# Cross attention 3 of a Perceiver kernel: leaky maximum as one activation with sum on ScalarE, scaling of the logarithms on Pool, one table set for the loop

**Profile.** The page is one execution under the profiler, slowest core; times in us unless marked ns, Lnnn a source line. Parts: engine busy times, 40 slices in busy tenths (PEclk is TensorE's granted clock), DMA queues, the critical chain, the costliest instruction groups (busy, mean ns, idle before and its releaser), DMA issues.

```text
span 2343.4 us, 36521 instructions
## 1 busy us (share of the span) xinstructions
PE 2017.7 (86%) x13415; PEld 1185.4 (51%) x13415; DVE 1447.3 (62%) x3518; ACT 1161.7 (50%) x2481; POOL 555.7 (24%) x849
## 2 busy tenths in 40 slices
PE   5999999998985899999998889988876877856776
PEld 2545554444553545554454655475555665624343
DVE  2577667784766377667784655412658994764462
ACT  2466666665433366566675611421527881613131
POOL 3132222213611322122200500000413441512030
PEclk8999999999987999999999989999988999978988
DMA  7455445560021655445541013520031322001100
GB/s 171 92 134 124 111 105 132 116 162 1 1 72 44 108 127 127 107 116 136 122 69 58 18 50 104 160 90 14 1 104 58 100 73 77 2 13 41 44 2 13
DMA packets 122546, 187.25 MB, mean 80 GB/s; under 512 B 22632, under 2 KB 70304, under 8 KB 122016
## 3 DMA queue, kind: packets, MB, share of 16 engines
q1 hardware_dynamic: 122368, 184.92, 31.8%
HBM read 131.86 MB, written 2.13 MB: 57 GB/s over the span
## 4 chain that ended last, share of the span: by engine, by line
PE 68%; DVE 16%; ACT 5%; SPq 4%; issue 2%; POOL 2%; DMA 2%; ACTq 0%; DVEq 0%; POOLq 0%
PE PS L712 9%; PE PS L694 9%; PE PS L663 8%; PE PS L310 7%; PE PS L318 6%; PE PS L630 5%; PE PS L618 4%; DVE WK L2108 3%; SPq L995 3%; PE PS L1637 2%; PE PS L1662 2%; PE PS L415 2%; PE PS L463 2%; PE PS L442 2%; ACT WK L514 2%
## 5 line engine op out<-in xcount | busy, mean ns | idle before, releaser
L768 DVE TENSOR_REDUCE WK<-PS 128x1 f32<-128x1024 f32 x512 | 609.2, 1221 | 310.4 <-PE PS L663 308.3
L874 ACT ACTIVATE WK<-PS 128x512 f32<-128x512 f32 x1024 | 542.0, 600 | 197.2 <-PE PS L694 191.2
L694 PE MATMUL PS<-WK 100*128 100x256 bf16 x2048 | 322.9, 275 | 7.1 <-ACT WK L874 6.4
L663 PE MATMUL PS<-WK 100*128 100x512 bf16 x1024 | 304.9, 381 | 8.7 <-DVE WK L768 3.7
L694 PEld LDWEIGHTS PS<-WK 100*128 100x128 bf16 x2048 | 166.8, 98 | 215.4 <-ACT WK L874 74.7
L712 PE MATMUL PS<-WK 128*32 128x256 f32 x3072 | 207.0, 386 | 0.0
L514 ACT ACTIVATE WK<-PS,WK 128x256 f32<-128x256 f32 (+1 forms) x320 | 140.6, 451 | 74.6 <-DVE WK L482 44.5
L540 POOL TENSOR_TENSOR WK<-WK 128x128 f32<-128x128 f32 (+1 forms) x128 | 65.0, 508 | 370.4 <-DVE WK L500 308.1
L936 POOL TENSOR_SCALAR WK<-WK 128x2 bf16<-128x2 f32 x64 | 12.5, 195 | 570.5 <-DVE WK L774 373.1
L712 PEld LDWEIGHTS PS<-WK 128*32 128x32 f32 x3072 | 80.6, 109 | 112.4 <-issue 78.0
L310 PE MATMUL PS<-HT,WB 128*128 128x512 f32 x248 | 120.8, 646 | 5.6 <-DVE HT L302 1.9
(11 more groups left out here) (334 smaller groups left out, 3303.9 us busy)
## 6 DMA issues: line engine op xcount, KB each, us to landing
WK<-WK SPq DMA_DIRECT2D x768, 64.0 KB
WB<-in_ctxT SPq DMA_DIRECT2D x78, 512.0 KB, 4.8
WK<-in_ctxT SPq DMA_DIRECT2D x40, 512.0 KB, 3.7
WA<-in_ctxT SPq DMA_DIRECT2D x26, 512.0 KB, 4.7
WK<-in_ctx SPq DMA_DIRECT2D x8, 1024.0 KB, 5.6
WK<-in_ctx SPq DMA_DIRECT2D x16, 512.0 KB, 3.9
WK<-scratch_q SPq DMA_DIRECT2D x12, 256.0 KB, 8.3
WB<-in_L3f_qkv SPq DMA_DIRECT2D x2, 1536.0 KB, 6.6
```

The costliest lines, as they stand in the source:

```text
L663: x = pe.e.matmul(b.ap[:, u, :], QS[0:100, h, bb * 256 + q * 128:bb * 256 + (q + 1) * 128], KS[s % 4][0:100, c * 1024 + u * 512:c * 1024 + ...
L694: x = pe.e.matmul(b.ap[:, j * 256:j * 256 + 256], KS[s % 4][0:100, kt * 128:(kt + 1) * 128], QS[0:100, h, bb * 256:bb * 256 + 256], start= ...
L768: dv.e.tensor_reduce(mt[:, n:n + 1], tile["R", L, s, n].rearrange("p a b -> p (a b)"), AX, ALU.max).then_inc(*dv.at("R", L, s, n))
L874: ac.e.activation(PR[n % NPR], tile["S", L, s, i], ACT.Exp).then_inc(*ac.at("E", L, s, i))
```

**Old kernel.**

- time, median of 3 runs: 2343.68 us (2337.89 to 2343.77)
- profiled execution: 2344.69 us, span 2343.4 us, granted TensorE clock 0.935
- busy over the whole span: PE 2017.7 us, DVE 1447.3, ACT 1161.7, POOL 555.7
- busy from 1763 to 1937 us, 174 us of the loop: PE 130.40 us, DVE 167.31, ACT 143.81, POOL 73.07; clock 0.93
- one window in the steady loop: 10.31 us (the scaling at L2137 starts at 1857.16 and at 1867.47 us)
- ScalarE's two table loads in a window: 1.28 us each, ahead of the logarithm (L2196) and of the exponential (L2204)

**Task.**

```python
def _focus(x, focusing_factor):
    x = jnp.abs(jnp.where(x >= 0, x, LEAKY_SLOPE * x)) + EPS      # slope 0.01, EPS 1e-6
    nrm = x.mean(axis=-1, keepdims=True)
    return jax.nn.softmax(jnp.log(x) * focusing_factor, axis=-1) * nrm

q = _focus(q @ Wq.T, focusing_factor)
k = _focus(k @ Wk.T, focusing_factor)
v = v @ Wv.T
qh, kh, vh = (_to_heads(q), _to_heads(k), _to_heads(v))           # 16 heads of 16
qh = _topk_sparsify(qh)                                           # the 11 largest of 16 stay
kh = _topk_sparsify(kh)
k_mean = kh.mean(axis=1)
z_inv = jnp.einsum('bnd,bd->bn', qh, k_mean) + EPS
kv = jnp.einsum('bnc,bnd->bcd', kh / sqrt_l, vh / sqrt_l)
y = jnp.einsum('bnc,bcd->bnd', qh, kv) / z_inv[..., None]
return y.transpose(0, 2, 1, 3).reshape(b, n, d) @ Wp.T
```

**Modification.** The leaky maximum becomes one ScalarE activation straight from PSUM, a parametric ReLU with slope -0.01, for each of the four tiles of a window, which also writes the row sum; the copy on ScalarE and the maximum on VectorE go away. The scaling by minus the focusing factor moves from VectorE to Pool, ahead of Pool's subtraction for the window before. In place of loading the logarithm's table ahead of the loop, one table set that holds logarithm, exponential and others is loaded there.

```diff
@@ -1912,7 +1912,8 @@
                 ac.wait_ge(pe, "r2f", t)
                 ac.e.activation(RR[:, t, :], tile["r2f", t][:, 0:256], ACT.Sigmoid).then_inc(*ac.at("r2f", t))
             end(ac, "l2f")
-            ln_act("ln3x", ACT.Ln)
+            ln_act("ln3x")
+            ac.e.preload_act_table_set("natural_log_exp_and_others")
 
         def l2f_pool():
             end(po, "l2f")
@@ -2007,7 +2008,7 @@
                         pe.wait_ge(d_ct3[(w - 1) % 3], w)
                     for i in range(NB):
                         if i % 2 == 0:
-                            b = take(ring, ("p3", u, i // 2), (dv, "f3", u, i // 2))
+                            b = take(ring, ("p3", u, i // 2), (ac, "f3", u, i // 2))
                             settle(b)
                         for k in range(2):
                             lhs = CT3[(w - 1) % 3] if w else HT
@@ -2085,23 +2086,12 @@
             after(dv, "l2f")
             dv.wait_ge(d_l3x)
             for u in range(NU + 3):
-                if u < NU:
-                    ax, sv = AX3[u % 3], ST3[u % 5]
-                    if unit[u] == 0:
-                        turn_dve("h3x", 0)
-                    for j in range(NB):
-                        dv.wait_ge(ac, "c3", u, j // 2)
-                        dv.wait_ge(pe, "p3", u, j // 2 * 2 + 1)
-                        if u >= 5:
-                            dv.wait_ge(po, "ec3", u - 5)
-                        dv.e.scalar_tensor_tensor(out=ax[:, j, :], in0=ax[:, j, :], scalar=1.0,
-                                                  in1=tile["p3", u, j // 2][:, (j % 2) * 256:(j % 2) * 256 + 256],
-                                                  op0=ALU.mult, op1=ALU.max, accum_out=sv[:, j:j + 1]).then_inc(*dv.at())
-                        dv.mark("f3", u, j // 2)
+                if u < NU and unit[u] == 0:
+                    turn_dve("h3x", 0)
                 v = u - 1
                 if 0 <= v < NU:
                     m8, n3 = M83[v % 2], AX3[v % 3].rearrange("p a (h c) -> p (a h) c", c=16)
-                    dv.wait_ge(dv, "n3", v)
+                    dv.wait_ge(po, "n3", v)
                     if v >= 2:
                         dv.wait_ge(po, "d3", v - 2)
                     for g in range(64):
@@ -2132,10 +2122,7 @@
                                                   in1=EC3[v % 4][:, 2 * j:2 * j + 2, :].rearrange("p a b -> p (a b)"),
                                                   op0=ALU.is_gt, op1=ALU.mult).then_inc(*dv.at("y3k", v, j))
                 if u < NU:
-                    axf = AX3[u % 3].rearrange("p a b -> p (a b)")
-                    dv.wait_ge(ac, "ln3", u)
-                    dv.e.tensor_scalar(axf, axf, ff, -1.0, ALU.mult, ALU.mult).then_inc(*dv.at("n3", u))
-                    dv.wait_ge(dv)
+                    dv.wait_ge(po, "n3", u)
                     dv.e.tensor_reduce(ST3[u % 5][:, 4:8], AX3[u % 3], AX, ALU.min).then_inc(*dv.at("l3", u))
             for f in range(2):
                 dv.wait_ge(pe, "qht", f, 3)
@@ -2173,12 +2160,15 @@
                 if u < NU:
                     if unit[u] == 0:
                         turn_act("h3x", 1)
-                    for j in range(2):
-                        ac.wait_ge(pe, "p3", u, 2 * j + 1)
+                    for j in range(NB):
+                        ac.wait_ge(pe, "p3", u, j // 2 * 2 + 1)
                         if u >= 3:
                             ac.wait_ge(po, "d3", u - 3)
-                        ac.e.activation(AX3[u % 3][:, 2 * j:2 * j + 2, :].rearrange("p a b -> p (a b)"), tile["p3", u, j],
-                                        ACT.Copy, scale=-0.01).then_inc(*ac.at("c3", u, j))
+                        if u >= 5:
+                            ac.wait_ge(po, "ec3", u - 5)
+                        ac.e.activation(AX3[u % 3][:, j, :], tile["p3", u, j // 2][:, (j % 2) * 256:(j % 2) * 256 + 256],
+                                        ACT.Prelu, alpha=-0.01, accum_out=ST3[u % 5][:, j:j + 1]).then_inc(*ac.at())
+                        ac.mark("f3", u, j // 2)
                 v = u - 2
                 if 0 <= v < NU:
                     ac.wait_ge(pe, "d3", v)
@@ -2192,7 +2182,7 @@
                         *ac.at("fb3", v))
                 if u < NU:
                     axf = AX3[u % 3].rearrange("p a b -> p (a b)")
-                    ac.wait_ge(dv, "f3", u, 1)
+                    ac.wait_ge(ac)
                     ac.e.activation(axf, axf, ACT.Ln, bias=epsc[:, 0:1], scale=1.0).then_inc(*ac.at("ln3", u))
                 v = u - 1
                 if 0 <= v < NU:
@@ -2226,9 +2216,14 @@
             po.wait_ge(d_hm)
             po.wait_ge(po)
             po.e.tensor_scalar(sel.rearrange("p x c -> p (x c)"), sel32, 1.0, 1.0, ALU.mult, ALU.mult).then_inc(*po.at("sel"))
-            for u in range(1, NU + 2):
+            for u in range(NU + 2):
+                if u < NU:
+                    axf = AX3[u % 3].rearrange("p a b -> p (a b)")
+                    po.wait_ge(ac, "ln3", u)
+                    po.wait_ge(po)
+                    po.e.tensor_scalar(axf, axf, ff, -1.0, ALU.mult, ALU.mult).then_inc(*po.at("n3", u))
                 v = u - 1
-                if v < NU:
+                if 0 <= v < NU:
                     n3 = AX3[v % 3].rearrange("p a (h c) -> p (a h) c", c=16)
                     t3 = M83[v % 2][:, :, 4:5].to_broadcast([128, 64, 16])
                     po.wait_ge(dv, "m83", v)
```

More of the change, by code:

```diff
@@ L62 @@
     matmul = transpose = activation = tensor_scalar = tensor_tensor = scalar_tensor_tensor = tensor_reduce = op
-    tensor_copy = reciprocal = memset = bn_stats = bn_aggr = max = match_replace = preload_act_table = dma_start = then_inc = op
+    tensor_copy = reciprocal = memset = bn_stats = bn_aggr = max = match_replace = preload_act_table = preload_act_table_set = dma_start = then_inc = op
 class Bank:
```

**Predicted.** TensorE's 8.5 us and an equally long cycle through all engines were taken to bound the window, set at 8.75 us; fifteen windows saving 1.5 us each (about 22 us) plus 2 at the start gave 2320 us, range 2312 to 2331.

**Effect.** Run time went down by 1.3%.

The changed kernel takes 2311.68 us (median of 4 runs, 2310.60 to 2315.73) against 2343.72 us before on the same chip. The ratio is 0.9872, with a 95% interval of 0.9852 to 0.9892: 32.0 us less.

The account below looks back on a forecast made before the run.

Parts of the forecast that it names:

- VectorE sets the pace, and TensorE is the next floor: Steady loop: VectorE works all of a 10.31 us window; after the change TensorE's 8.5 us is the next floor.
- the 7.6 us forecast: VectorE's work per window after losing the leaky maximum (1.36 us) and the scaling (1.31 us): about 7.6 us.
- ScalarE loses both table loads and comes to about 7.4 us: ScalarE per window: loses copies and two 1.28 us loads, gains four activations of about 0.5 us, about 7.4 us.
- A window of 8.75 us: Steady loop: window length taken for the changed kernel, above the 8.5 us of both TensorE and the cycle through all engines.
- neither fits perfectly: Steady loop: reason given for taking 8.75 us where TensorE and the cycle through all engines each make about 8.5 us.
- the margin of 0.25 us: Steady loop: allowance in the 8.75 us window above the two 8.5 us limits.
- The ring: Loop cycle: transposes, sign, square, logarithm, Pool's scaling, Pool's subtraction, next transposes; with two new activations in front, about 8.5 us.
- the last two new activations: Term of the cycle through all engines, in front of the sign: 1.0 us on ScalarE.
- Fifteen windows save 22 us, the start 2: Loop: fifteen windows from filling to draining save 1.5 us each, about 22 us; the start gives 2 more.
- The time, 2320 us: Whole kernel: predicted 2320 us, range 2312 to 2331, the high end being a Pool pass of 2 us.
- The strongest way to a slower kernel: ScalarE: no common table set, so three loads a window, 7.4 us becomes 11.2, costing about 14 us: 2358 us.

**Why the prediction came out right in kind and too small in size.**

The main cause of the measured gain: VectorE paced the loop with 10.31 us of work a window and no idle time; the change takes 2.67 us from it, the window falls to TensorE's 8.33 us, and the loop from 206.9 to 171.2 us. With either half of VectorE's relief put back the window is 8.95 us (the scaling back on VectorE: 2315.8 us in all) or 8.96 us (the maximum back: 2330.6 us). These two totals differ by 15 us although the windows are alike: in their profiles 5.1 us of it lie ahead of the loop, 5.1 in the loop and 4.9 behind it. So the windows carry the argument, and not the totals.

*VectorE sets the pace, and TensorE is the next floor.* Right. With the one table set alone, nothing else changed, the window stayed at 10.31 us and the kernel at 2344.2 us (before: 2343.2). In the changed kernel TensorE is busy 62.00 of 62.00 us, and with half of each projection left out the window fell further, to 7.58 us. There VectorE was busy 45.53 of 45.53 us, so the 7.6 us forecast for what is left on it holds as well.

*ScalarE loses both table loads and comes to about 7.4 us.* Right in its place in the argument: the loads are free while VectorE paces, and not once it is relieved. With the loads put back into the changed kernel ScalarE works without a gap, 9.38 us a window, and the kernel takes 2333.3 us: 21.6 more than as changed, 19.7 of them in the loop. Less the two loads and their handovers, 2.6 us, that is 6.8 us of work where 7.4 was forecast; the new activations take about 0.36 us from start to start and not 0.5.

*A window of 8.75 us, since a ring of 8.5 us stands beside TensorE's 8.5 and "neither fits perfectly".* This is the step that failed: both sums were a little long, and the margin of 0.25 us for their collision did not show. The ring had one term too many, the last two new activations at 1.0 us. They wait for the projection, which TensorE does before the transposes, and not for the transposes. What returns is transposes to sign (0.64 us from start to start in the kernel before), sign, square and logarithm (3.39 us, as predicted), Pool's scaling (1.12 us where 1.3 was estimated from 512 columns), the subtraction (2.0) and some 0.4 of handovers: 7.6 us. With half of each projection left out the window was 7.58 us, and the transposes did wait for the subtraction; VectorE's own work was as long there, so the ring is at most that. In the changed kernel the new activations do hold the sign back by 0.3 us (it starts 0.93 us after the transposes start), but the subtraction still ends 0.62 us before the next transposes start, so the ring does not hold up TensorE. TensorE's own work is 8.33 us a window and not 8.49: from the transposes' start to the projection's end by its length are 8.5 us in both kernels, but where nothing is waited for the next transposes start 0.17 us before that end.

*Fifteen windows save 22 us, the start 2.* Between the first and the last transposes there are 16 steps, and they went from 162.15 to 130.78 us: 31.4 us. Start and drain gave 2.7 and 1.7. In all 35.7 us of the loop where 24 were forecast.

*The time, 2320 us.* It came out at 2311.7 us, just at the low end of the range of 2312 to 2331, and at 2309.9 us, 2 us below it, when the changed kernel was run again: 32.0 us reached the end (33.8 the second time). That it met the range at all is partly luck, since the loop's 35.7 us alone would have given 2308 us. In the profiled executions the unchanged work ahead of the loop took 3.3 us less and that behind it 5.0 more (389.8 before, 394.8 and 396.7 after), at a lower granted clock of TensorE. A kernel with a window of 8.95 us showed 389.8 there and one with 8.96 us 394.7, so the loop's density does not settle it. All four profiles with 394.7 us or more have the scaling on Pool and whole projections; what the cause is stays open.

*The strongest way to a slower kernel, three loads a window, 2358 us.* It did not happen: no load stands in the changed loop; logarithm, exponential, sign, square and the new activation run on one set.

**What to carry to other kernels.**

In a software-pipelined loop write down the sum of each engine and the longest ring: the window is the largest of them, and a part of a change is worth what it takes off the largest at that moment. The same two table loads were worth 0 while VectorE paced and 1.05 us a window (8.33 against 9.38) after it was relieved, so measure parts both alone and as the one part left out. When the limits lie close, check which instructions are really in the ring before adding a margin for the collision. And when one engine is seen to wait, look whether another works all the time: with half of each projection left out TensorE waited for Pool while VectorE had no idle time at all, and the two limits could not be told apart.

**What the runs showed of the hardware.**

VectorE's scaling of 1,024 columns at L2137 in the kernel before takes 0.75 us by itself and 1.30 or 2.50 us beside Pool's subtraction. From the timelines of VectorE and Pool in the kernel before:

```profile
1760.15 0.75 DVE L2137 TENSOR_SCALAR WK<-WK,sm 128x1024 f32<-128x1024 f32 x1 [1.22 <-ACT WK L2196]
...
1768.31 0.75 DVE L2137 TENSOR_SCALAR WK<-WK,sm 128x1024 f32<-128x1024 f32 x1
...
1783.79 2.50 DVE L2137 TENSOR_SCALAR WK<-WK,sm 128x1024 f32<-128x1024 f32 x1
```

```profile
1768.49 2.43 POOL L2238 TENSOR_TENSOR WK<-WK 128x1024 bf16<-128x1024 f32 x1 [14.87 <-DVE WK L2108]
1783.56 2.17 POOL L2238 TENSOR_TENSOR WK<-WK 128x1024 bf16<-128x1024 f32 x1 [12.64 <-DVE WK L2114]
...
1855.74 2.17 POOL L2238 TENSOR_TENSOR WK<-WK 128x1024 bf16<-128x1024 f32 x1 [5.23 <-DVE WK L2114]
```

The scaling that starts at 1783.79 ends at 1786.29, 0.56 us after Pool's subtraction ends (1785.73); the one in the steady loop runs from 1857.16 to 1858.46, 0.55 us after Pool's (1857.91). Both look held until Pool is done. Where the scaling started first (at 1768.31, Pool's subtraction at 1768.49) it took 0.75 us and the subtraction 2.43 in place of 2.17. So of the 1.31 us that the move took off VectorE, about 0.56 was waiting for Pool, by an estimate from these rows (1.31 less 0.75). The Trainium skill, page "SBUF — State Buffer", section "Who interferes with whom", says that VectorE and GpSimd share a pair of ports as an exclusive lock, for some modes of VectorE, and that the one that comes second is blocked to the end of the other's instruction; these rows agree.

A table load took ScalarE 1.28 us, and the activation behind it started 1.30 us after the load's start (1850.01 to 1851.31, in the changed kernel with the logarithm's table loaded ahead of the loop in place of the common set; the square before the load ended at 1850.00). The Trainium skill, page "ScalarE: Activation LUTs", section "What ACT_TABLE_LOAD costs", adds a drain of about 1.38 us to a load of about 1.28; no such drain shows here between the square before, the load and the logarithm behind, and the window's 9.38 us has no room for it.
